# Moving transposes, the rank product and softmax sums in the token stage, and cutting probabilities times values into quarter-array products

**Profile.** One profiled execution on the slowest core, in us unless ns is written; L12 is line 12 of the kernel. 1 busy time (PEld: TensorE's weight loads), 2 busy tenths in 40 slices (PEclk: granted clock), 3 DMA queues, 4 the chain that ended last, 5 costly groups with the idle time before them and its releaser, 6 DMA issues. The chain is left out here.

```text
span 2032.2 us, 50014 instructions
## 1 busy us (share of the span) xinstructions
PE 1816.6 (89%) x14529; PEld 1423.7 (70%) x14529; DVE 1490.3 (73%) x3935; ACT 1038.9 (51%) x2257; POOL 557.1 (27%) x773
## 2 busy tenths in 40 slices
PE   5799999999999999999999999974899999988886
PEld 4678888888888887888888888864455555546664
DVE  6678888888888888888888888863444444429997
ACT  4555656666665656666665656651222323223333
POOL 1111212111121212111121212110344444427776
PEclk8899999999999999999999999997899999989998
DMA  5345555555555555555555555546999999979994
GB/s 188 72 122 147 132 148 133 149 128 130 144 131 150 130 147 132 145 133 134 145 127 149 128 149 132 136 133 192 338 294 288 298 288 309 292 197 395 404 394 174
DMA packets 540056, 384.01 MB, mean 189 GB/s; under 512 B 423848, under 2 KB 432168, under 8 KB 539944
## 3 DMA queue, kind: packets, MB, share of 16 engines
q1 hardware_dynamic: 519456, 324.99, 55.7%
q0 software_dynamic: 14336, 35.66, 7.5%
q10 hardware_dynamic: 6208, 22.68, 2.9%
HBM read 232.46 MB, written 150.63 MB: 189 GB/s over the span
## 5 line engine op out<-in xcount | busy, mean ns | idle before, releaser
L615 ACT COPY kT<-bank 48x256 f32<-48x256 f32 x512 | 308.7, 603 | 11.0
L890 POOL TENSOR_SCALAR ve<-mv 128x1 f32<-128x1 f32 x192 | 42.2, 220 | 893.6 <-DVE mv L725 893.6
L457 PE MATMUL bank<-wgu,xfT 128*128 128x416 f32 x512 | 193.2, 377 | 18.6 <-ACT xfT L615 18.2
L615 ACT COPY qT<-bank 48x256 f32<-48x256 f32 x512 | 187.8, 367 | 33.9 <-PE bank L450 23.0
L1097 PE MATMUL e_gu<-w,xgT 128*128 128x384 f32 x512 | 183.5, 502 | 15.4 <-DMA w<-w_ed 12.4
L458 PE MATMUL bank<-wgu,xfT 128*128 128x416 f32 x512 | 183.1, 358 | 0.0
L908 POOL TENSOR_TENSOR x<-yn,xres 128x512 f32<-128x512 f32 x64 | 81.6, 1275 | 238.5 <-DVE yn L729 238.5
L1097 PEld LDWEIGHTS e_gu<-w,xgT 128*128 128x128 f32 x512 | 92.9, 191 | 74.1 <-DMA w<-w_ed 9.9
L1258 DVE SCALAR_TENSOR_TENSOR tanh<-tanh,e_gu 128x192 f32<-128x192 f32 x64 | 22.7, 354 | 165.8 <-ACT tanh L1184 165.8
L1341 POOL DMA_INDIRECT acc_scratch<-eo,sidx x64 | 101.5, 1586 | 121.4 <-ACT eo L1180 105.9
L1120 PE MATMUL e_ps<-w,hidT 96*128 96x512 f32 x256 | 127.7, 621 | 1.6 <-ACT hidT L1172 0.9
(11 more groups left out here) (178 smaller groups left out, 4849.9 us busy)
## 6 DMA issues: line engine op xcount, KB each, us to landing
w<-w_eg SPq DMA_DIRECT2D x60, 768.0 KB
acc_scratch<-zero SPq DMA_DIRECT2D x130, 256.0 KB, 4.2
w<-w_ed SPq DMA_DIRECT2D x60, 384.0 KB
xf_scratch<-xf SPq DMA_DIRECT2D x64, 288.0 KB, 2.1
xin<-x SPq DMA_DIRECT2D x64, 256.0 KB, 3.0
v_scratch<-v SPq DMA_DIRECT2D x64, 256.0 KB, 3.7
vbd<-v_scratch SPq DMA_DIRECT2D x128, 128.0 KB, 3.3
o_scratch<-o SPq DMA_DIRECT2D x256, 64.0 KB, 2.3
```

The source lines that it names most:

```text
L457: nc.tensor.matmul(dst, a[:, 0], b[:, 0], start=(n == 0), stop=False)
L615: nc.scalar.copy(dst, src).then_inc(done.sem, 1)
```

**Old kernel.**

| what | value |
|---|---|
| time, median of 3 runs (lowest to highest) | 2039.34 us (2036.21 to 2047.08) |
| the profiled execution's own time, its span | 2034.23 us, 2032.2 us |
| mean granted TensorE clock | 0.974 |
| busy over the span: PE, DVE, ACT, POOL | 1816.6, 1490.3, 1038.9, 557.1 us |
| busy from 600 to 1400 us: PE, DVE, ACT | 734.84, 647.80, 485.20 us |
| granted clock from 600 to 1400 us | 0.99 |

**Computes.**

```python
cq = h_t @ Wc + bc
q = (cq @ Wcq + bcq).reshape(b, s, H, DH)
...
v = (ckv @ Wv + bv).reshape(b, s, H, DH)
scores = jnp.einsum('bsid,bsjd->bsij', q, k) * SCALER
attn = jax.nn.softmax(scores, axis=-1)
out = jnp.einsum('bsij,bsjd->bsid', attn, v).reshape(b, s, DKQV)
return out @ Wo + bo
...
x = x + _layernorm(_L0_attn_ref(_layernorm(x, axis=-1), ...), axis=-1)
x = x + _layernorm(_L0_ffn_ref(_layernorm(x, axis=-1), ...), axis=-1)
```

**Patch.**

- In the product of probabilities and values, 16 matmuls with 128 rows of contraction and 64 columns (half of `vbd` being zeros) become 32 with 64 rows of contraction and 32 columns, each in one quarter of the array; two rows of quarters write two banks, b4 and b5. `vbd` loses its zeros and their memset. VectorE's scaling into `o` becomes two instructions, and the latents' product, which writes b5, now waits for them.
- TensorE: the transposes of `xf` move from behind the latents' product to the head of the iteration; those of `xn` from ahead of the transposes of `prob` to behind the product with `wck`; the rank matmul from behind the product of probabilities and values to ahead of it.
- ScalarE: the copy of `xfT` moves to the head of the iteration, the gate's exponential behind the copies of `probT` and `xT`.
- VectorE: the low part of `xfT` moves up; `chosen`, the row sums of `prob` and their reciprocals move ahead of `y`; the scaling into `o` comes ahead of the low part of `xT` and the gate's last steps.
- SyncE: the stores of `xf` and `h` move from the end of an iteration to the next one, between the store of `o` and its load.

```diff
+        pv_ps = (b4[:, 0:256], b5[:, 0:256])
...
-        vbd = sb("vbd", [P, 2, NBLK, 2, DH])
+        v_all = sb("vbd", [P, 4 * D])
+        vbd = v_all[:, 0:2 * D].rearrange("p (a n d) -> p a n d", a=2, d=DH)
...
-        vs = vbd[:].rearrange("p a n b d -> p (a n b d)")
+        vs = v_all[:]
...
-        d_pv = count("d_pv")
+        d_pv = count("d_pv", 2)
...
+                if active(i - 6):
+                    sp.wait_ge(d_r.sem, d_r.at(i - 6))
+                    settle(sp)
+                    sp.dma_start(rows(xf_d, i - 6), xf[:, par, :]).then_inc(xf_out[par].sem, 16)
+                    sp.wait_ge(d_h.sem, d_h.at(i - 6))
+                    settle(sp)
+                    sp.dma_start(rows(h_d, i - 6), h[:, par]).then_inc(h_out[par].sem, 16)
+                if active(i - 3):
...
-                    sp.wait_ge(zeroed, 3)
+                    sp.wait_ge(part_lo, KD + 3 + KD)
...
-                        sp.dma_start(vbd[64 * b:64 * b + 64, 1 - par, :, b, :], src[b]).then_inc(v_in[1 - par].sem, 16)
-                if active(i - 5):
-                    sp.wait_ge(d_r.sem, d_r.at(i - 5))
-                    settle(sp)
-                    sp.dma_start(rows(xf_d, i - 5), xf[:, 1 - par, :]).then_inc(xf_out[1 - par].sem, 16)
-                    sp.wait_ge(d_h.sem, d_h.at(i - 5))
-                    settle(sp)
-                    sp.dma_start(rows(h_d, i - 5), h[:, 1 - par]).then_inc(h_out[1 - par].sem, 16)
+                        sp.dma_start(vbd[64 * b:64 * b + 64, 1 - par], src[b]).then_inc(v_in[1 - par].sem, 16)
...
+                if active(i - 5):
+                    pe.wait_ge(d_ln[2].sem, d_ln[2].at(i - 5))
+                    pe.wait_ge(a_pT.sem, a_pT.at(i - 3, 1))
+                    transposes(s0, [xf[:, 1 - par, n * P:(n + 1) * P] for n in range(KD)], pe_xfT)
...
+                    pe.wait_ge(d_pv.sem, d_pv.at(i - 3))
...
-                if active(i - 5):
-                    pe.wait_ge(d_ln[2].sem, d_ln[2].at(i - 5))
-                    pe.wait_ge(a_pT.sem, a_pT.at(i - 3, 1))
-                    transposes(s0, [xf[:, 1 - par, n * P:(n + 1) * P] for n in range(KD)], pe_xfT)
...
-                if active(i + 1):
-                    pe.wait_ge(d_ln[0].sem, d_ln[0].at(i + 1))
-                    pe.wait_ge(a_kT.sem, a_kT.at(i - 2))
-                    transposes(b2, [xn[:, n * P:(n + 1) * P] for n in range(KD)], pe_xT)
...
+                if active(i + 1):
+                    pe.wait_ge(d_ln[0].sem, d_ln[0].at(i + 1))
+                    pe.wait_ge(a_kT.sem, a_kT.at(i - 2))
+                    transposes(b2, [xn[:, n * P:(n + 1) * P] for n in range(KD)], pe_xT)
+                if active(i - 5):
+                    pe.wait_ge(d_r.sem, d_r.at(i - 5, 7))
+                    pe.wait_ge(a_pT.sem, a_pT.at(i - 2))
+                    nc.tensor.matmul(rank_ps, chosen[:], tri[:], start=True, stop=True).then_inc(pe_rank.sem, 1)
+
...
-                    pe.wait_ge(d_q.sem, d_q.at(i - 1, 1))
+                    pe.wait_ge(d_q.sem, d_q.at(i - 1))
...
-                        for g in range(2):
-                            last = nc.tensor.matmul(b4[64 * g:64 * g + 64, n * 64:n * 64 + 64],
-                                                    probT[:, n, 64 * g:64 * g + 64],
-                                                    vbd[:, par, 2 * n + g].rearrange("p b d -> p (b d)"),
-                                                    start=True, stop=True)
+                        for b in range(2):
+                            for g in range(2):
+                                h = (b + g) % 2
+                                last = nc.tensor.matmul(pv_ps[h][64 * g:64 * g + 64, n * DH:n * DH + DH],
+                                                        probT[64 * h:64 * h + 64, n, 64 * g:64 * g + 64],
+                                                        vbd[64 * h:64 * h + 64, par, 2 * n + g],
+                                                        start=True, stop=True)
...
-                if active(i - 5):
-                    pe.wait_ge(d_r.sem, d_r.at(i - 5, 7))
-                    pe.wait_ge(a_pT.sem, a_pT.at(i - 2))
-                    nc.tensor.matmul(rank_ps, chosen[:], tri[:], start=True, stop=True).then_inc(pe_rank.sem, 1)
-
...
+                if active(i - 5):
+                    act.wait_ge(pe_xfT.sem, pe_xfT.at(i - 5))
+                    act.wait_ge(pe_gu.sem, pe_gu.at(i - 6))
+                    copy(xfT[:, 0].rearrange("p k t -> p (k t)"), s0, a_xfT)
...
-                if active(i - 5):
-                    act.wait_ge(pe_xfT.sem, pe_xfT.at(i - 5))
-                    act.wait_ge(pe_gu.sem, pe_gu.at(i - 6))
-                    copy(xfT[:, 0].rearrange("p k t -> p (k t)"), s0, a_xfT)
...
-                if active(i - 5):
-                    act.wait_ge(d_r.sem, d_r.at(i - 5, 4))
-                    nc.scalar.activation(ex[:], lg[:, 0:E], ACT.Exp, bias=ntop[:, 0:1],
-                                         accum_out=esum[:, 0:1]).then_inc(a_gate.sem, 1)
...
+                    act.wait_ge(d_r.sem, d_r.at(i - 5, 4))
+                    nc.scalar.activation(ex[:], lg[:, 0:E], ACT.Exp, bias=ntop[:, 0:1],
+                                         accum_out=esum[:, 0:1]).then_inc(a_gate.sem, 1)
+                if active(i - 5):
...
+                if active(i - 5):
+                    dve.wait_ge(a_xfT.sem, a_xfT.at(i - 5))
+                    low_part(xfT, s0, d_xfT)
...
-                if active(i - 5):
-                    dve.wait_ge(a_xfT.sem, a_xfT.at(i - 5))
-                    low_part(xfT, s0, d_xfT)
...
+                if active(i - 5):
+                    dve.wait_ge(d_r.sem, d_r.at(i - 5, 6))
+                    dve.wait_ge(pe_rank.sem, pe_rank.at(i - 6))
+                    nc.vector.tensor_tensor(chosen[:], lgr[:, 0:E], lg[:, 0:E], ALU.not_equal).then_inc(d_r.sem, 1)
+                if active(i - 2):
+                    dve.wait_ge(a_exp.sem, a_exp.at(i - 2))
+                    nc.vector.tensor_reduce(ssum[:], prob[:].rearrange("p n t h -> p n (t h)"), AX.X,
+                                            ALU.add).then_inc(d_s.sem, 1)
+                if active(i - 2):
+                    dve.wait_ge(d_s.sem, d_s.at(i - 2, 8))
+                    dve.wait_ge(d_pv.sem, d_pv.at(i - 3))
+                    nc.vector.reciprocal(srec[:], ssum[:]).then_inc(d_s.sem, 1)
...
-                if active(i - 5):
-                    dve.wait_ge(d_r.sem, d_r.at(i - 5, 6))
-                    dve.wait_ge(pe_rank.sem, pe_rank.at(i - 6))
-                    nc.vector.tensor_tensor(chosen[:], lgr[:, 0:E], lg[:, 0:E], ALU.not_equal).then_inc(d_r.sem, 1)
...
-                if active(i - 5):
-                    dve.wait_ge(a_gate.sem, a_gate.at(i - 5))
-                    nc.vector.reciprocal(erec[:], esum[:]).then_inc(d_r.sem, 1)
-                    dve.wait_ge(d_r.sem, d_r.at(i - 5, 8))
-                    nc.vector.tensor_scalar(xf[:, 1 - par, D:D + E], ex[:], erec[:, 0:1], None, ALU.mult).then_inc(d_r.sem, 1)
-                if active(i - 2):
-                    dve.wait_ge(a_exp.sem, a_exp.at(i - 2))
-                    nc.vector.tensor_reduce(ssum[:], prob[:].rearrange("p n t h -> p n (t h)"), AX.X,
-                                            ALU.add).then_inc(d_s.sem, 1)
-                if active(i + 1):
-                    dve.wait_ge(a_xT.sem, a_xT.at(i + 1))
-                    low_part(xT, b2, d_xT)
-                if active(i - 2):
-                    dve.wait_ge(d_s.sem, d_s.at(i - 2, 8))
-                    dve.wait_ge(d_pv.sem, d_pv.at(i - 3))
-                    nc.vector.reciprocal(srec[:], ssum[:]).then_inc(d_s.sem, 1)
...
-                    nc.vector.tensor_tensor(o[:].rearrange("p (n d) -> p n d", d=DH),
-                                            b4[:].rearrange("p (n d) -> p n d", d=DH),
-                                            srec[:].unsqueeze(2).broadcast_to([P, NBLK, DH]), ALU.mult).then_inc(d_pv.sem, 1)
+                    for b in range(2):
+                        nc.vector.tensor_tensor(o[:].rearrange("p (n b d) -> p b n d", b=2, d=DH)[:, b],
+                                                pv_ps[b].rearrange("p (n d) -> p n d", d=DH),
+                                                srec[:].rearrange("p (n b) -> p b n", b=2)[:, b].unsqueeze(2).broadcast_to(
+                                                    [P, NBLK // 2, DH]), ALU.mult).then_inc(d_pv.sem, 1)
...
+                if active(i + 1):
+                    dve.wait_ge(a_xT.sem, a_xT.at(i + 1))
+                    low_part(xT, b2, d_xT)
...
+                if active(i - 5):
+                    dve.wait_ge(a_gate.sem, a_gate.at(i - 5))
+                    nc.vector.reciprocal(erec[:], esum[:]).then_inc(d_r.sem, 1)
+                    dve.wait_ge(d_r.sem, d_r.at(i - 5, 8))
+                    nc.vector.tensor_scalar(xf[:, 1 - par, D:D + E], ex[:], erec[:, 0:1], None, ALU.mult).then_inc(d_r.sem, 1)
+
...
```

(29 more changed lines are left out.)

**Predicted.** TensorE, busy 735 of 800 us, was taken to bound the token stage. Savings of 1.1 to 1.2 us per tile, less about 0.3, leave 0.8 to 0.9, some 50 us over 62 tiles: 1990 us, between 1960 and 2028.

**Effect.** Change in run time: -3.1%.

| | before | changed |
|---|---|---|
| time, median (lowest to highest) | 2042.19 us (2036.21 to 2047.08) | 1978.13 us (1976.13 to 1980.21) |
| span of the profiled execution | 2032.2 us | 1977.9 us |
| mean distance from the scores of one tile to the next, 300 to 1308 us | 20.79 us | 20.03 us |
| first gathered rows transposed for the experts | 1431.5 us | 1380.2 us |
| span from there to the end | 600.7 us | 597.7 us |

The ratio is 0.9688, with a 95% interval from 0.9656 to 0.972: 3.1% faster. Of the 54.3 us by which the two profiled spans differ, 51.3 us had been gained when the token stage handed over to the experts. So nearly the whole gain lies in the token stage: 0.76 us per tile in its steady part, and 0.80 us in each of 64 tiles when the stage's start and end are counted in.

What follows compares the result with a forecast made beforehand.

Steps and rivals of the forecast that it cites:

- The wait for oin should go: TensorE's 0.72 us wait per tile: VectorE scales o about 1.2 us sooner, so store and load start sooner; 0.6 us saved.
- The moved stores of xf and h fit between o's store and load: Transfers through DRAM in the token stage: the moved stores fit between o's store and load; no size of its own.
- The wait for probT is filled: TensorE's 0.45 us wait per tile: filled by the transposes of xn and the rank product; 0.4 us saved.
- The xfT wait goes in name only: TensorE's 0.36 us wait per tile: 0.1 us saved, the rest returning as the scores' wait for kT behind ScalarE's chain.
- The quartered product saves 0.1 us, at best 0.5: Product with the values on TensorE, 1.15 us: 64 instructions with half the columns save 0.1 us per tile, at best 0.5.
- The split scaling: Scaling into o on VectorE, cut in two: adds about 0.15 us to VectorE, which has slack.
- New waits take 0.3 us back: TensorE in the token stage: new waits, mostly of the latents on o's scaling, cost about 0.3 us per tile.
- the way to a slower kernel which the prediction named: Latents wait 1.2 us or more per tile for VectorE's scaling gating b5: about 2050 us; chance of slower 0.07.

**Why the prediction was right, and where its terms were off.**

The prediction was 1990 us, faster, within 1960 to 2028 us; measured were 1978.13 us against 2042.19 us. The main cause of the gain is the new order of steps, not the new product: with all the moves and the old product the kernel took 1977.16 us, with the new product and no move 2061.31 us, which is slower than before by a ratio of 1.0085 (1.0037 to 1.0132). The moves took waits away from TensorE, which bounds the token stage. From 600 to 1300 us its listed waits fell from 40.0 us in 34 tiles to 16.6 us in 35, that is from 1.18 to 0.47 us per tile, and a tile of 128 tokens went from 20.79 to 20.03 us.

- **The wait for oin should go, for 0.6 us per tile.** The mechanism holds. VectorE now scales o 0.32 us after the product ends, not 1.43 us, and the trip through DRAM starts earlier. With all the moves and the old product, putting the row sums, their reciprocals and the scaling back behind the low part of xT made the kernel 26.6 us slower (2003.78 against 1977.16 us), 0.37 us per tile. The term was too large. The prediction took 26.7 us in 37 tiles, with one wait of 6.8 us in it from the end of the stage; from 600 to 1300 us it was 18.0 us in 34 tiles, 0.53 us each, of which 0.12 us stayed.
- **The moved stores of xf and h fit between o's store and load.** They do: the load of oin starts 4.30 us after the store of o (median from 600 to 1260 us), and it was 4.29 us before. This counts for more than the prediction said, since the early scaling depends on it. With these two stores put back, they waited for the gate's last step, which VectorE now does behind the scaling, and SyncE, which works in order, held up the store of o by them: it was issued 2.85 us after the scaling's end, not 0.14 us. The kernel took 2219.97 us, slower than before any change.
- **The wait for probT is filled, for 0.4 us.** This holds: it was 0.45 us per tile and is 0.01 us. With the transposes of xn and the rank matmul back in their old places it returned as 0.49 us, and the tile grew by 0.36 us in the traces. By the timed ratio (0.9718 against 0.9688) it is 0.1 us, so the size is not settled.
- **The xfT wait goes in name only, for 0.1 us.** The forecast that it would return as a wait of the scores for kT is what the trace shows: 0.20 us of the one gone, 0.20 us of the other there (7.0 us in 35 tiles). With the transposes, the copy and the low part of xf back in their old places a tile was 0.21 us longer in the traces, and the timed ratio was 0.9703 against 0.9688, which is 0.05 us per tile; the 0.1 us lies between. What the prediction did not see is a second effect: the xf transposes now stand between the product and the steps that need VectorE's latT (the low part of the transposed latents) and its scaling. With them in the old place TensorE's listed waits for these two were 0.19 us per tile.
- **The quartered product saves 0.1 us, at best 0.5.** It saved 0.01 us: 64 records of 32 columns take 1.14 us, and 32 of 64 columns took 1.15 us. The scores, 64 records of 64 columns on quarters, take 1.16 us, so with as many records half the columns made 0.02 us. Why twice the records on quarters took as long as 32 on halves is not shown. The Trainium skill's page "TensorEngine Tiling (Array Packing)", section "Instruction Overhead", says that a matmul has a fixed cost of about 60 cycles, so that fewer columns than that save nothing. By that rule going from 64 to 32 columns should give next to nothing, and the trace agrees. The split scaling added 0.05 us to VectorE (0.74 against 0.69 us), not 0.15.
- **New waits take 0.3 us back, mostly those of the latents for the scaling.** The mechanism is there and the size was too large. In the changed kernel the scaling holds the latents (the product of the transposed x with `wlat`) in 18 of 33 tiles, by 0.11 us per tile in the mean, in pauses too short for the waits list. A gap ahead of the transposes of xf (0.07 us per tile) and a wait for qT (2.7 us in 2 tiles, 0.08 us per tile) are new besides; the gap comes with the new product, the wait does not, as it stands in the list with the old product too. Without the moves the term is much larger: with the new product alone the latents waited 0.94 us per tile. That is the way to a slower kernel which the prediction named, and the early scaling and the xf transposes keep most of it away. The same page of the Trainium skill, section "Gotcha 1: PSUM Pressure", says that different row tiles write to different banks. The new product does so, and its second bank, b5, is what makes the latents depend on the scaling at all, as that 0.94 us shows.

The errors partly cancel: by the waits list the oin term is 0.41 us instead of 0.6 and probT 0.44 instead of 0.4; the wait for xfT (0.20 us) and the new one of the scores for kT (0.20 us) cancel each other, where 0.1 us of gain was counted; the product is 0.01 instead of 0.1, and the other listed new waits are 0.15 instead of 0.3, or 0.25 with the short pauses of the latents. The list accounts for 0.70 of the 0.76 us by which the tile shrank; the rest is not assigned. That the forecast of about 50 us for the token stage agrees with the 51.3 us measured is therefore in part luck. The medians differ by 64 us and the profiled spans by 54.3 us, because the profiled execution of the kernel before was 8 us under its median (2034.23 us) and that of the changed kernel 1.7 us over its own. The exact size of the two smaller moves stays open: their timed ratios, 0.9718 and 0.9703, lie within the intervals, and the traces are of one execution each.

**What to carry to other kernels.**

When a loop's engines run fixed lists, first list the bounding engine's waits and look for steps without a pending input to put there; but check who waits in the same queue of the engine that issues the transfers, since two stores in the wrong place cost 242 us here. Cutting a small matmul into quarters of the array bought nothing here: the records doubled as the columns halved, the time went from 1.15 to 1.14 us, and it took a second bank whose next user had to wait. A wait of 0.1 or 0.2 us can be missing from a list of waits; the distance between two starts shows it. A move is best judged by what the steps behind it need from the other engines, not only by the wait that it removes.

**What was not expected of the hardware.**

- The clock of TensorE multiplied the cost of a wait. With the stores put back, an idle stretch of about 2.4 us, which came in every tile, was followed in nearly all of them by a granted clock of 0.50 (1.2 GHz) for 2.5 us and more (0.50 from 919.50 to 922.00 us), so that the mean clock from 600 to 1300 us was 0.93 where the changed kernel has 1.00. A tile grew by 3.95 us, of which 2.3 us were idle time and 1.6 us were work at the lower clock.
- 64 matmul records on quarters of the array took 1.14 us with 32 columns and 1.16 us with 64, 18 ns per record. 32 records on halves of the array with 64 columns took 1.15 us, 36 ns per record, so two halves and four quarters gave the same time for the same work.
- With the new product an idle gap of 0.16 us stands ahead of the next transposes in about every other tile (2.4 us in 15 of 35 tiles), and with the old product it is not there. What causes it is not shown.
